# Two-part routing of a mixture-of-experts block: 18 full tiles routed during the fourth attention batch, and GpSimd making the lower halves of the last batch's attention rows

## What was changed

Routing is done in two parts. The first (`pre`) covers the three batches that are finished (15 token tiles, `NPRE`): its steps stand at the ends of the eight pair iterations of the fourth batch on VectorE (`pre_step`), its exponentials on ScalarE, its tables on GpSimd, and its counting and its 30 mapping matmuls (`map_pre`, after `O(1)`) on TensorE. It fills 18 tiles that are all full; what is left over, and batch four, goes to the second part (`post`), of at most 24 tiles, whose steps stand behind the first twelve tiles of the second block (`post_step`), with 40 mapping matmuls behind tiles 10 and 11. The number of tiles stays 42. The first part goes through the experts upward and the second downward, so twelve expert loads are made instead of eight; the first two, and four gathers, are issued in the first block, into a ring that now shares its memory with the attention weights, `v` and `prob`. In the last batch GpSimd makes `ylo` in place of VectorE. At the start the second copy of the images is loaded from device memory, shifted, rather than copied within SBUF, the first batch's text is loaded ahead of `w_k`, and the second group of patches is multiplied ahead of the turning of `w_v`.

```diff
-NTILE = (2 * NTOK + E * (SLOT - 1)) // SLOT
+NPRE = (B - 1) * NT
+PRE = -(-(2 * (B - 1) * T - E * (SLOT - 1)) // SLOT)
+POST = (2 * NTOK - PRE * SLOT + E * (SLOT - 1)) // SLOT
+NTILE = PRE + POST
+FAR = 64.0 * SLOT
...
+    def pick(self, k):
+        v = self.nc.vector
+        self.link(v.tensor_tensor(self.eq, self.eq, self.ahead.unsqueeze(1).to_broadcast([128, self.n, E]), ALU.mult))
+        self.link(v.tensor_reduce(self.r[:, 7, :], self.eq, AX.X, ALU.max))
+        self.link(v.tensor_tensor(self.one_hot[:, k, :, :], self.eq, self.spread(self.r[:, 7, :]), ALU.is_equal))
...
-    units += [("O", i) for i in range(NT)]
+    units += [("O", i) for i in range(2)] + ([("M", 0)] if last else []) + [("O", i) for i in range(2, NT)]
...
+        def load_expert(sp, ring, e):
+
+            s = e % NRING
+            for h in range(2):
+                sp.dma_start(ring[h][:, s * WE:(s + 1) * WE].bitcast(F32).rearrange("p (k n) -> p k n", k=NPIECE),
+                             wsplit[h, e].rearrange("k p n -> p k n")).then_inc(we_in, 16)
...
+            def above(name, h, at, shape, dt=F32):
+                return nc.alloc_sbuf_tensor_at(name, shape, dt, offset=ring_at[h] + 4 * (3 * CC * HD + at))
+
+            weights_a, weights_b = (r[:, 0:3 * CC * HD] for r in ring)
+            prob = above("prob", 0, 0, [128, 2, 2, P_LEN])
+            tail = above("tail", 0, 4 * P_LEN, [128, NRING * WE - 3 * CC * HD - 4 * P_LEN])
+            v_mem = above("v_mem", 1, 0, [128, NT * HD])
...
+                                rows = x[2 * g + side, ch].rearrange("(r y) w -> y r w", y=P)
+                                for half in range(2):
+                                    at = half * KP + ch * P
+                                    into = px[g][at:at + P, 64 * side + 1:64 * side + T0, :].rearrange("y (r q) d -> y r (q d)", r=G)
+                                    sp.dma_start(into[:, :, 0:IMG - half * DX],
+                                                 rows[:, :, half * DX:IMG]).then_inc(px_in[g], 16)
...
-                    for b in range(PIECES // BATCH_PIECES - 1, B):
-                        store_batch(b)
+                    store_batch(B - 2)
                     for k in range(2):
                         sp.wait_ge(es_out[k], 16 * PIECES)
+                    sp.wait_ge(unit_ready, frames[B].is_ready(("K", NPAIR - 1)))
+                    load_expert(sp, ring, 0)
+                    sp.wait_ge(unit_ready, frames[B].is_ready(("M", 0)))
+                    sp.wait_ge(we_in, 32)
+                    sp.sem_inc(we_ready, 1)
+                    load_expert(sp, ring, 1)
+                    store_batch(B - 1)
                     sp.wait_ge(h_out, 32 * B)
...
+                    def loads():
+
+                        pool.wait_ge(tile_hot_made, 1)
+                        pool.wait_ge(weigh_made, 2)
+                        for k in range(2):
+                            for a, of in enumerate((idf[:, 0:NPRE], weigh[:, k, 0:NPRE])):
+                                nc.gpsimd.tensor_tensor(load_a[:, k, :, a, :], tile_hot_a[:, k, :, :],
+                                                        of.unsqueeze(2).to_broadcast([128, NPRE, PRE]),
+                                                        ALU.mult).then_inc(load_made, 1)
...
+                            if p == 0 and last:
+                                make_tables()
                         if last:
+                            loads()
+                            for i in range(NT):
+                                pool.wait_ge(yhi_done, b * NT + i + 1)
+                                nc.gpsimd.tensor_tensor(ylo[i % 2][:, :, 0:SIZE[i]], yT[:, :, START[i]:START[i] + SIZE[i]],
+                                                        yhi[i % 2][:, :, 0:SIZE[i]].bitcast(F32), ALU.subtract
+                                                        ).then_inc(ylo_done, 1)
                             rstd_of(norm_no(b, 1, last), 0, NT - 1)
                             rstd_of(norm_no(b, 1, last), NT - 1, NT)
+                            pool.wait_ge(x2_out, 32 * (B - 1))
+                            for k in range(2):
+                                pool.wait_ge(es_out[k], 16 * PIECES)
+                            pool.wait_ge(row_made, 1)
+                            for t in range(NHEAD):
+                                gather(nc.gpsimd, t)
...
+                    def map_pre(fr):
+                        pe.wait_ge(hot_made, 2)
+                        pe.wait_ge(load_made, 4)
+                        pe.wait_ge(y_done, 1 + B * NPAIR)
+                        for k in range(2):
+                            for n in range(NPRE):
+                                mm = nc.tensor.matmul(y_text[:, 0:2 * PRE], lane_hot_a[k][:, n, :].bitcast(F32),
+                                                      load_a[:, k, n, :, :].rearrange("p a t -> p (a t)"),
+                                                      start=(k + n == 0), stop=(k * n == NPRE - 1))
...
+                            if last and i == 1:
+                                map_pre(fr)
...
+                    def pre_step(fr, p):
+
+                        if p == 0:
+                            for k in range(2):
+                                dve.wait_ge(es_out[k], 16 * PIECES)
+                            dve.wait_ge(xhat_free, B)
+                            dve.wait_ge(unit_free, fr.is_free(("L", B - 2)))
+                            pre.shift().then_inc(exp_asked, 1)
+                        elif p == 1:
+                            dve.wait_ge(consts, NCONST)
+                            dve.wait_ge(valid_made, 2)
+                            dve.wait_ge(exp_given, 1)
+                            pre.scale()
+                            pre.top(1)
+                            pre.pick(0)
+                            pre.drop()
+                        elif p == 2:
+                            pre.top(4)
+                            pre.pick(1)
+                            pre.differ().then_inc(pair_asked, 1)
+                            pre.choose().then_inc(chosen_made, 1)
+                        elif p == 3:
+                            dve.wait_ge(unit_free, fr.is_free(("C", 0)))
+                            pre.prefix(upto_a, range(4))
+                            nc.vector.tensor_copy(count, upto_a[:, 0, NPRE - 1, :])
...
+                        elif p == 4:
+                            dve.wait_ge(pair_given, 1)
+                            link(nc.vector.tensor_scalar(r_a[:, 5, :], r_a[:, 6, :], 1.0, None, ALU.add))
...
+                        elif p == 5:
+                            link(nc.vector.tensor_tensor(eq_a, rank[:, 0:NPRE, :], taken.unsqueeze(1).to_broadcast([128, NPRE, E]),
+                                                         ALU.is_ge))
...
+                        else:
+                            k = p - 6
+                            nc.vector.tensor_tensor(lane_hot_a[k], slot_f[:, 1, k, :].unsqueeze(2).to_broadcast([128, NPRE, SLOT]),
+                                                    lanes.unsqueeze(1).to_broadcast([128, NPRE, SLOT]), ALU.is_equal
+                                                    ).then_inc(hot_made, 1)
...
+                    def pre_rows(fr):
+
+                        dve.wait_ge(unit_ready, fr.is_ready(("M", 0)))
+                        link(nc.vector.tensor_scalar(empty_a, y_text[:, 0:PRE], 0.0, lane_of, ALU.is_equal, ALU.mult))
+                        nc.vector.tensor_tensor(row[:, 0:PRE], y_text[:, 0:PRE], empty_a, ALU.add).then_inc(row_made, 1)
+                        nc.vector.tensor_copy(share2[:, 0:PRE], y_text[:, PRE:2 * PRE]).then_inc(unit_free, 1)
...
+                            if last:
+                                pre_step(fr, p)
...
+                    def landed(n):
+                        sp.wait_ge(we_in, 32 * n)
+                        sp.sem_inc(we_ready, 1)
+
+                    landed(2)
+                    for e in range(2, E):
...
+                        load_expert(sp, ring, e)
+                        landed(e + 1)
+                    sp.wait_ge(tables, 2)
+                    for e in reversed(range(NRING)):
+                        end = sp.value_load(end_i[0:1, E + NRING + e:E + NRING + e + 1], min_val=PRE, max_val=NTILE)
+                        sp.wait_ge(down_ready, end + 1)
+                        load_expert(sp, ring, e)
+                        landed(E + NRING - e)
...
+                        if t in (8, 9):
+                            loads(t - 8)
...
+                    def map_post(k):
+                        pe.wait_ge(lane_made, 6)
+                        pe.wait_ge(load_made, 4 + 2 * (k + 1))
+                        for n in range(k * ND, (k + 1) * ND):
+                            mm = nc.tensor.matmul(map_bank[:, 0:2 * POST], lane_hot[:, n, :],
+                                                  load[:, n, :, :].rearrange("p k t -> p (k t)"),
```

(168 more changed lines are left out.)

460 lines of the change are left out of this document (241 added, 219 removed).

## The computation

```python
h = concat([cls, patches(x) @ W + b], axis=1) + pos_emb        # (4, 37, 256)
h = concat([h, txt], axis=1)                                   # (4, 549, 256)
n = layernorm(h)
q, k, v = (einsum('ntc,hdc->nhtd', n, w) for w in (w_q, w_k, w_v))   # 16 heads of 64
a = softmax(where(causal, -inf, q @ k.T / 8), axis=3)
h = h + (a @ v).reshape(4, 549, 1024) @ w_o
n = layernorm(h)
probs = softmax(n @ router)                                    # 8 experts
weights, indices = top_k(probs, 2); weights = softmax(weights)
y_e = (silu(n @ gate_e) * (n @ up_e)) @ down_e                 # gate, up 256x512, down 512x256
out = h + sum over the two chosen experts of weight * y_e
```

## The kernel as it stood

| what | us |
|---|---|
| median of 3 runs (lowest to highest) | 903.7 (902.88 to 906.13) |
| the profiled execution | 904.82 |
| its span | 903.1 |
| busy: TensorE matmul / VectorE / ScalarE / GpSimd | 812.8 / 534.8 / 409.3 / 375.9 |

### Its profile

How to read it: one execution, slowest core, us unless ns; L and a number is a source line. 1 busy time by engine, 2 the same in 40 slices (tenths; PEclk the granted TensorE clock), 3 DMA queues, 4 the chain that set the end, 5 groups by cost and what they waited for, 6 DMA issues and landing times. The chain is left out here.

```text
span 903.1 us, 18204 instructions
## 1 busy us (share of the span) xinstructions
PE 812.8 (90%) x6272; PEld 657.9 (73%) x6272; DVE 534.8 (59%) x1564; ACT 409.3 (45%) x1156; POOL 375.9 (42%) x460
## 2 busy tenths in 40 slices
PE   4899999999999999999999999883579999999992
PEld 3667777887777797777787777672568877788882
DVE  1677777666777665777675676645814444344441
ACT  1357767516777714777641766620013322222320
POOL 1046566304665503576420534501524444455542
PEclk8899999999999999999999999995559999999997
DMA  9503333112343203334201000005754566633334
GB/s 225 175 16 126 130 106 118 60 62 94 118 132 110 100 1 132 106 110 137 84 35 51 2 1 2 2 1 190 279 174 94 152 167 184 187 60 59 60 42 117
DMA packets 57327, 90.34 MB, mean 100 GB/s; under 512 B 5974, under 2 KB 27080, under 8 KB 57192
## 3 DMA queue, kind: packets, MB, share of 16 engines
q1 hardware_dynamic: 49176, 78.16, 26.1%
q0 software_dynamic: 8064, 11.02, 7.3%
HBM read 53.11 MB, written 37.68 MB: 101 GB/s over the span
## 5 line engine op out<-in xcount | busy, mean ns | idle before, releaser
L415 POOL TENSOR_TENSOR prob<-prob,share 128x549 f32<-128x549 f32 (+4 forms) x288 | 187.1, 684 | 178.4 <-DVE share L959 178.4
L746 ACT ACTIVATE prob<-prob,low 128x549 f32<-128x549 f32 (+4 forms) x320 | 168.8, 530 | 101.9 <-DVE low L953 101.9
L953 DVE CUSTOM_DVE_ANT_0 prob<-work,mask 128x552 f32<-128x552 f32 (+4 forms) x320 | 134.4, 458 | 42.0 <-PE work L551 41.8
L1272 POOL DMA_INDIRECT ysum<-yb,row x42 | 66.5, 1584 | 109.8 <-DMA ysum<-yb,row 77.8
L611 PE MATMUL y_text<-shared,v_mem 128*64 128x512 f32 (+4 forms) x640 | 101.0, 427 | 1.0 <-DVE shared L984 0.9
L423 POOL TENSOR_TENSOR shared<-shared,es_hi 128x512 fp32r<-128x512 f32 x48 | 52.3, 1111 | 80.8 <-ACT es_hi L777 80.8
L488 PE MATMUL work<-xhi,weights_a 128*128 128x276 f32 x256 | 78.4, 306 | 7.0 <-DVE low L953 6.4
L727 ACT ACTIVATE qk_hi<-work 128x552 fp32r<-128x552 f32 x64 | 40.4, 632 | 86.2 <-PE work L490 86.2
L582 PE MATMUL turned<-ident,prob 128*128 128x128 f32 x448 | 72.2, 292 | 5.8 <-POOL prob L415 5.8
L490 PE MATMUL work<-xhi,weights_b 128*128 128x276 f32 x256 | 75.0, 293 | 0.0
L489 PE MATMUL work<-xlo,weights_a 128*128 128x276 f32 x256 | 74.9, 293 | 0.0
(11 more groups left out here) (203 smaller groups left out, 2022.9 us busy)
## 6 DMA issues: line engine op xcount, KB each, us to landing
ring<-wsplit SPq DMA_DIRECT2D x16, 1536.0 KB, 9.9
wsplit<-es_hi SPq DMA_DIRECT2D x48, 256.0 KB, 2.7
wsplit<-shared SPq DMA_DIRECT2D x48, 256.0 KB, 3.2
shared<-_L_ffn_kernel_gating_EDF SPq DMA_DIRECT2D x16, 256.0 KB, 2.7
shared<-in_L_ffn_kernel_up_EDF SPq DMA_DIRECT2D x16, 256.0 KB, 2.8
shared<-in_L_ffn_kernel_down_EFD SPq DMA_DIRECT2D x16, 256.0 KB, 2.9
out<-ysum SPq DMA_DIRECT2D x1, 2196.0 KB, 8.9
acc<-in_txt SPq DMA_DIRECT2D x4, 512.0 KB, 9.1
```

The costliest lines, as they stand in the source:

```text
L415: nc.gpsimd.tensor_tensor(rows, rows, share[0:SIZE[i], p % 2, i, h:h + 1].to_broadcast([SIZE[i], SEEN[i]]), ALU.mult).then_inc(norm_done, 1)
L746: nc.scalar.activation(rows, rows, ACT.Exp, scale=-1.0, bias=low[0:SIZE[i], p % 2, i, h:h + 1], accum_out=total[0:SIZE[i], p % 2, i, h:h + ...
L953: nc.vector.tensor_tensor_reduce(dst, src, m, 1.0, 3.0e38, ALU.add, ALU.min, low[rows, p % 2, i, h:h + 1]).then_inc(unit_free, 1)
```

## Timing with the edit

Run time went up by 1.7%.

The changed kernel took 918.99 us (median of 4; 918.54 to 920.79) against 903.29 us before, a ratio of 1.0171 (95% interval 1.0145 to 1.0198): about 16 us slower, where 21 us faster was forecast. The profiled execution has a span of 919.1 us, before 903.1.

What follows compares the result with a forecast made beforehand. TensorE was taken to bound both blocks, waiting for routing between them. The terms, -44 + 7.6 + 8 + 2 + 2 + 5 - 2, gave about -21 us: 882 us, between 866 and 894.

Steps and rivals of the forecast that it cites:

- The gap: Between the blocks, TensorE's 49 us wait for routing shrinks to about 5 us: some 44 us saved.
- The mapping: On TensorE, 70 mapping matmuls at full clock inside busy stretches, against 80 in 17.33 us at half clock: adds 7.6 us.
- VectorE's routing steps in the fourth batch: At pair ends, some 60 steps and two fills, 2.5 to 4.5 us per pair, delay TensorE by about 8 us.
- The expert loads, twelve instead of eight: Twelve two-piece loads, 9.9 us each to landing, six inside the first 18 tiles, slow gathers and scatters: adds 5 us.
- The second part's routing steps between the tiles: In the second block, these steps mostly fit between tiles: adds 2 us.
- GpSimd making the last batch's lower halves in place of VectorE: In the projection, GpSimd takes 2.2 us for 1024 columns: adds about 2 us.
- The reordered loads at the start: At the kernel's start, the change gives perhaps 2 us.
- The way to end slower that the prediction named: Steps delay pairs by full length, about 20 us; expert loads starve the first part by 20: about 908 us; slower 0.03.

## Afterwards

### Why the prediction was wrong

The main cause: the work taken out of the gap between the blocks cost more, put among busy matmuls, than the gap had cost. The gap gave back 42.5 us. The mapping matmuls (which turn the routing tables into row numbers and weights) took about 25 us of TensorE's time in their new places, VectorE's routing steps at the ends of the fourth batch's pairs about 15, and the four expert loads that were not needed before 11 to 15. With the mapping and those four loads taken away together the changed kernel took 883.86 us, 2.3% faster than the kernel before; with the mapping alone taken away 901.07, with the loads alone 907.15, against 918.99 with all of it and 903.29 before (904.06 when measured again beside these). The routing steps were not taken out of the changed kernel; put into the kernel before by themselves they cost it 21 us.

Point by point:

- *The gap, forecast -44 us.* Right. From the projection's last row to the first gate matmul it took 58.24 us before and 15.76 after, so 42.5 went.

- *The mapping, forecast 7.6 us.* The step that failed most. It took 17.33 us for 80 matmuls, so 70 new ones at twice the clock should cost 7.6 us. But the trace holds two records for each of these float32 matmuls: the 80 records are 40 matmuls of the program (two groups of 20 token tiles), and 30 + 40 are 140 records. By the same working, at half of 0.217 us each, that is already 15.2 us. And the full clock was not kept. In the projection TensorE went from 1.00 to 0.50 some 3 us into the mapping, with no idle time at all, and 60 records took 10.2 us; at tile 10 the clock was already lost in a wait of 5.1 us, at tile 11 it fell during the mapping, and behind both the gate matmuls took 0.43 us a step instead of 0.24. With the mapping cut to 1 matmul per group the projection took 13.59 us instead of 23.97 and tiles 10 and 11 together 14.6 us less, 25 us, and the clock stayed at 1.00 through the projection, behind the same wait of 2.23 us. The Trainium skill, "TensorE: Matmul & The Clock Gate", Part 1, says that the clock is granted by how busy the engine has been of late, and that idle gaps lose it. The longer waits of the fourth batch agree with that (a lower clock behind a wait of 2.47 us), though a wait of 2.23 us ahead of the projection left it at 1.00. The fall inside the mapping, at a busy share of 1.00 in the records, is not one that an idle gap explains: with the clock kept, 60 records at the eleven per us of its first 3 us would have taken 5.5 us and not 10.2, an estimate. What in these short matmuls lowers it was not tried.

- *VectorE's routing steps in the fourth batch, forecast 8 us.* Right in kind; the term was half of what it measured. The forecast let each pair's steps be paid less the 1 us of idle time ahead of them. Measured: that stage went from 103.03 to 118.09 us, and chained steps of about the same number and width put into the kernel before, without anything else of the change, cost 18.2 us there and 21 in all (VectorE was busy 25.4 us longer with them, 20.2 in the change). What was left out is the second price of a wait: TensorE waited 2.47 us at one pair's end, and then ran at 0.62 and 0.68 of its clock for the next 10 us; from there to the same matmul of the next pair it took 18.0 us instead of 13.3.

- *The expert loads, twelve instead of eight, forecast 5 us, in the first part.* The wrong place. Up to tile 9 the tiles lost 8 us against 4.88 us each, and the kernel before lost about 11 of its own, at tiles 10 to 21, under its loads. The price came in the second part: the loads of experts 3 to 0 brought the DMA engines from 0.35 to 0.78, scatters took by turns 8 and 4 us to land where they had all taken about 4, and tiles 27 to 32 lost 11 us; without these four loads all of it went (907.15 us).

- *The second part's routing steps between the tiles, forecast 2 us.* Their own time is hidden but for 1 us at tiles 1 to 3. A wait that was not in the sum cost more: GpSimd makes the second part's tables behind a scatter, that scatter stood behind late ones, and TensorE waited 5.1 us before the mapping. That the first part's loads made the scatters late is likely (beside them the DMA engines were busy 0.85 of the time and a scatter took 5.7 us to land, the median) but was not tried. With the mapping nearly gone that wait was 5.4 us, and tile 10 still took 8.2 us too long.

- *GpSimd making the last batch's lower halves in place of VectorE, forecast 2 us.* Right: with all but 2 of the 30 mapping matmuls away, the projection took 13.59 us against 11.05 before, 0.5 of it those two; two of its tiles came 1.2 us late each, with waits of 0.5 and 0.9 us for GpSimd.

- *The reordered loads at the start, forecast -2 us.* Not shown. In the profiled execution the fourth batch's second scores came 1.95 us earlier, but this point varied by more than that: 493.5 to 497.9 us in four executions with the new start, 493.5 and 495.5 in two with the old.

The way to end slower that the prediction named, steps paid in full and starving expert loads, was closer about the steps (20 us there, 15 measured) and wrong about the first part's loads; the mapping, the largest loss, was not among the ways to end slower, only in the sum at 7.6 us.

### What to carry to other kernels

Before work is moved from a gap into a stage that TensorE limits, count it in that stage's currency: the program's matmuls against the trace's records, at the clock that these matmuls themselves will leave, and the clock of what follows them. A chain of small operations at the end of a loop's turn is mostly paid when the next turn begins with the same engine (15 us for 20 us of it here), however much idle time the engine shows elsewhere. A second pass over the same weights is a second load, and its price falls on whatever shares the DMA engines then.

### What the runs showed of the hardware

The clock fell to half while TensorE was busy without a break on matmuls of 36 columns with a weight load each: 1.00 up to 617 us, 0.50 from 618, and still 0.58 over the next 3.8 us of ordinary matmuls. It did the same in the execution without the second part's loads (1.00 up to 618 us, 0.50 from 619) and not where the mapping was cut. A wait of 2.47 us in the middle of dense work was followed by 0.62 over 4 us; one of 2.23 us ahead of the projection was not followed by a fall. In this kernel a float32 matmul of 36, 48 or 84 columns stands as two records, 30 as 60, 40 as 80; the Trainium skill, "FP8 and Floating Point Precision", section "TensorE Precision Notes", gives true FP32 four passes through the array, and the records do not show more than the two.
